# Long filter's windows of v by TensorE transposes, short filter as diagonal products, and a later start of GpSimd's statistics

### What is the reference?

```python
# attention part, per sequence: L = 512 tokens, D = 128 = 4 heads x 32, chunks of 32 tokens
q, k, v = (_short_conv(h @ W.T, conv_w) for ...)          # 4 taps, then silu
delta = _delta_rule(q, k, v, beta)                        # inverse of a 32x32 triangle per chunk, scan over 16 chunks
short = _fir_conv(v, fir_short_w)                         # causal, per channel, 3 taps
longp = _fir_conv(v, fir_long_w)                          # causal, per channel, 63 taps
paths = (short, longp, delta, v)
gate_in = concat([h] + [stats(p) for p in paths])         # mean and variance of each head's 32 values
probs = floor_and_normalise(softmax(gelu(gate_in @ w1) @ w2))
out = rmsnorm(sum(probs[i] * paths[i])) @ Wo.T            # then residual, a second norm and a second attention
```

### Which lines change?

TensorE transposes the 16 windows of v out of a padded tile (64 zero columns ahead of v) into four PSUM banks, and ScalarE copies them to the tile that the long filter reads; the way through HBM is gone, and the Toeplitz blocks are shifted by one row. The short filter becomes three accumulating products of diagonal matrices, which ScalarE makes from the identity, with shifted views of v; ScalarE copies the result. GpSimd's two additions are gone, and its statistics wait for the inverse.

```diff
-        kF, qF, vF = sb("kF", T), sb("qF", T), sb("vF", T)
+        kF, qF, vPast = sb("kF", T), sb("qF", T), sb("vPast", PAST + T)
+        vF = vPast[:, PAST:]
-        shTap = [shF, sb("sh1", T), sb("sh2", T)]
+        shDiag = sb("shDiag", SHORT * P)
+        WINDOW_BANKS = (2, 5, 6, 4)
 # SyncE
-                sp.dma_start(v_dram[0:LONG - 1, :], a["zeros"][0:LONG - 1, :]).then_inc(s("v_zeros_above"), 16)
-                sp.dma_start(v_dram[LONG - 1 + T:, :], a["zeros"][0:VROWS - (LONG - 1 + T), :]).then_inc(s("v_zeros_below"), 16)
...
-                sp.wait_ge(s("v_chunked"), 1)
-                for h in range(H):
-                    sp.dma_start(v_dram[LONG - 1:LONG - 1 + T, DH * h:DH * h + DH].rearrange("(c i) d -> i c d", i=C),
-                                 cm(p_val[V])[heads[h]]).then_inc(s("v_stored"), 16)
-                sp.wait_ge(s("v_stored"), 16 * H)
-                sp.wait_ge(s("v_zeros_above"), 16)
-                sp.wait_ge(s("v_zeros_below"), 16)
-                sp.dma_start(win[0:WIN, :].rearrange("p (c d) -> p c d", d=D),
-                             bass.AP(v_dram.tensor, 0, [[D, WIN], [C * D, NC], [1, D]])).then_inc(s("win_loaded"), 16)
 # TensorE, behind the modulation rows
+                pe.wait_ge(s("v_past_filled"), 1)
+                pe.wait_ge(s("v_ready"), 1)
+                pe.wait_ge(s("beta_taken"), 1)
+                pe.wait_ge(s("A_ready"), 1)
+                for n, b in enumerate(WINDOW_BANKS):
+                    for c in range(4 * n, 4 * n + 4):
+                        m = pe.transpose(bank[b][0:WIN, D * (c % 4):D * (c % 4) + D], vPast[:, C * c:C * c + WIN], ident)
+                    m.then_inc(s("windows_turned"), 1)
+
                 pe.wait_ge(s("q_ready"), 1)
-                pe.wait_ge(s("A_ready"), 1)
                 for c in range(NC):
                     for h in range(H):
                         m = pe.matmul(bank[7][heads[h], C * c:C * c + C], chunk(kF, c)[heads[h]], chunk(qF, c)[heads[h]], start=True, stop=True)
                 m.then_inc(s("kq_made"), 1)

+                pe.wait_ge(s("diagonals_ready"), 1)
+                pe.wait_ge(s("windows_taken"), len(WINDOW_BANKS))
+                for d in range(SHORT):
+                    m = pe.matmul(bank[6], cols(shDiag, d), vPast[:, PAST - d:PAST - d + T], start=d == 0, stop=d == SHORT - 1)
+                m.then_inc(s("short_made"), 1)
+
                 pe.wait_ge(s("q_ready"), 1)
                 for k in range(2):
...
                 busy(WARM[2], 1)
                 pe.wait_ge(s("toep_loaded"), 16)
-                pe.wait_ge(s("win_loaded"), 16)
+                pe.wait_ge(s("windows_taken"), len(WINDOW_BANKS))
 # ScalarE, behind k's norms
-                act.wait_ge(s("v_ready"), 1)
                 f = THIRD["fir_short"].start
-                for d, y in enumerate(shTap):
-                    act.activation(y[:], vF[:], ACT.Identity, scale=third[:, f + SHORT - 1 - d:f + SHORT - d]).then_inc(s("short_tap"), 1)
+                for d in range(SHORT):
+                    i = act.activation(cols(shDiag, d), ident, ACT.Copy, scale=third[:, f + SHORT - 1 - d:f + SHORT - d])
+                i.then_inc(s("diagonals_ready"), 1)
+                for n, b in enumerate(WINDOW_BANKS):
+                    act.wait_ge(s("windows_turned"), n + 1)
+                    act.activation(win[0:WIN, 4 * D * n:4 * D * n + 4 * D], bank[b][0:WIN, :], ACT.Copy).then_inc(s("windows_taken"), 1)
+
+                act.wait_ge(s("short_made"), 1)
+                act.activation(shF[:], bank[6], ACT.Copy).then_inc(s("short_ready"), 1)
 # GpSimd
+                pool.memset(vPast[:, 0:PAST], 0.0).then_inc(s("v_past_filled"), 1)
...
-                for d in range(1, SHORT):
-                    pool.wait_ge(s("short_tap"), d + 1)
-                    i = pool.tensor_tensor(shF[:, d:], shF[:, d:], shTap[d][:, 0:T - d], ALU.add)
-                    if d < SHORT - 1:
-                        steps.link(i)
-                i.then_inc(s("short_ready"), 1)
...
+                pool.wait_ge(s("inverse_ready"), 1)
                 statistics(V, "v_squared", 0)
 # host: the Toeplitz blocks
-        toep[i:i + LONG, :, i] = wl.T
+        toep[WIN - C - LONG + 1 + i:WIN - C + 1 + i, :, i] = wl.T
```

More of the change, by code:

```diff
@@ L23 @@
 WIN = 96
-VROWS = C * (NC - 1) + WIN
+PAST = WIN - C
 NPATH = 4
@@ L256, in build @@
         picks5 = [t[:].rearrange("p (r h s d) -> p r h s d", r=3, s=SLOTS, d=FD) for t in picks]
-        v_dram = nc.dram_tensor("v_padded", (VROWS, D), F32, kind="Internal").ap()
         slot_dram = nc.dram_tensor("qk_slots", (TURNED[0], 2, SLOTS, FD * FH, P), BF16, kind="Internal").ap()
@@ L1507, in arrange @@
     for i in range(C):
-        toep[i:i + LONG, :, i] = wl.T
+        toep[WIN - C - LONG + 1 + i:WIN - C + 1 + i, :, i] = wl.T
     taps = np.stack([f[f"attn_{k}conv_w"].T for k in "qkv"]).reshape(1, 3 * TAPS * D)
-    shared = dict(second=second, taps=taps, third=third, fourth=fourth, toep=toep.reshape(WIN, D * C), narrow=narrow.reshape(NROWS, 3 * D), zeros=np.zeros((LONG, D), np.float32))
+    shared = dict(second=second, taps=taps, third=third, fourth=fourth, toep=toep.reshape(WIN, D * C), narrow=narrow.reshape(NROWS, 3 * D))
     cores = []
```

### What did one profiled run look like?

One profiled execution on the slowest core, in us unless ns is written; L12 is line 12 of the kernel. 1 busy time (PEld: TensorE's weight loads), 2 busy tenths in 40 slices (PEclk: granted clock), 3 DMA queues, 4 the chain that ended last, 5 costly groups with the idle time before them and its releaser, 6 DMA issues.

```text
span 136.3 us, 4138 instructions; the slowest of 8 cores (131.8 to 136.3 us)
## 1 busy us (share of the span) xinstructions
PE 103.0 (76%) x1715; PEld 74.2 (54%) x1716; DVE 86.2 (63%) x304; ACT 56.5 (41%) x135; POOL 43.6 (32%) x78
## 2 busy tenths in 40 slices
PE   6789999991355854865848984634697988999993
PEld 6767643690354743744635853523495776246772
DVE  0644999999994644188596678658697949112021
ACT  3354111960004524515732944752333231777340
POOL 4134300079988889999000000000037000000000
PEclk9999888888655555555555555555556666688888
DMA  4799987326000000000000112534000000000011
GB/s 126 199 233 305 226 228 225 49 81 149 5 5 5 5 2 5 7 0 5 0 7 0 38 42 48 131 81 98 0 0 2 5 0 0 0 0 5 0 38 38
DMA packets 11842, 8.16 MB, mean 60 GB/s; under 512 B 8432, under 2 KB 10960, under 8 KB 11600
## 3 DMA queue, kind: packets, MB, share of 16 engines
q1 hardware_dynamic: 11536, 7.48, 22.2%
q10 hardware_dynamic: 288, 0.43, 1.1%
HBM read 6.60 MB, written 1.34 MB: 58 GB/s over the span
## 4 chain that ended last, share of the span: by engine, by line
PE 44%; DVE 27%; DMA 12%; issue 9%; ACT 5%; SPq 2%; DVEq 0%
DMA early<-in_taps 5%; DMA shared<-v_padded 4%; PE psum L670 4%; PE psum L744 4%; DVE mx_tile L1348 3%; PE psum L597 3%; DMA v_padded<-paths 3%; PE psum L498 3%; PE psum L541 3%; PE psum L572 3%; PE psum L607 3%; PE psum L749 3%; PE psum L776 2%; DVE prod L1276 2%; PE psum L759 2%
## 5 line engine op out<-in xcount | busy, mean ns | idle before, releaser
L1097 POOL TENSOR_TENSOR base<-h,fourth 128x512 f32<-128x512 f32 x1 | 1.3, 1263 | 36.3 <-DVE h L1315 36.3
L468 PE MATMUL psum<-constants 128*128 128x128 f32 x62 | 10.9, 350 | 1.1 <-POOL constants L1015 1.1
L468 PEld LDWEIGHTS psum<-constants 128*128 128x128 f32 x62 | 10.4, 260 | 1.8 <-POOL constants L1015 1.1
L1348 DVE TENSOR_REDUCE mx_tile<-psum 128x2 f32<-128x512 f32 (+4 forms) x16 | 9.9, 648 | 1.9 <-PE psum L694 1.9
L997 ACT ACTIVATE shared<-psum 128x512 f32<-128x512 f32 (+1 forms) x16 | 8.1, 570 | 5.0 <-PE psum L744 3.0
L694 PE MATMUL psum<-early 96*128 96x128 bf16 (+3 forms) x41 | 7.3, 306 | 3.1 <-DVE mx_tile L1348 1.7
L541 PE MATMUL psum<-shared 96*32 96x16 f32 x256 | 3.7, 212 | 6.6 <-issue 3.6
L581 PE MATMUL psum<-uC,kC 32*32 32x32 f32 x120 | 5.2, 245 | 4.6 <-DVE uC L1216 3.2
L488 PE MATMUL psum<-hT,early 128*128 128x512 f32 (+3 forms) x16 | 8.7, 704 | 0.0
L358 ACT ACT_TABLE_LOAD x6 | 7.7, 1283 | 1.7 <-PEq L1523 1.7
L541 PEld LDWEIGHTS psum<-shared 96*32 96x32 f32 x256 | 3.4, 139 | 7.0 <-issue 7.0
(11 more groups left out here) (245 smaller groups left out, 280.9 us busy)
## 6 DMA issues: line engine op xcount, KB each, us to landing
shared<-in_toep SPq DMA_DIRECT2D x1, 1536.0 KB, 14.0
fourth<-in_fourth SPq DMA_DIRECT2D x1, 1098.0 KB, 16.5
early<-in_taps SPq DMA_DIRECT2D x3, 256.0 KB, 6.5
shared<-v_padded SPq DMA_DIRECT2D x1, 768.0 KB, 6.1
third<-in_third SPq DMA_DIRECT2D x1, 711.5 KB, 10.9
early<-qk_slots SPq DMA_DIRECT2D x3, 192.0 KB, 3.1
qk_slots<-parts SPq DMA_DIRECT2D x4, 96.0 KB, 2.3
second<-in_second ACTq DMA_DIRECT2D x1, 289.0 KB, 4.7
```

Of the source, the lines that this page charges most:

```text
L468: pe.matmul(bank[to][:, 3 * P:], constants[:, 0:P], constants[:, 0:P], start=True, stop=True)
L1348: dve.tensor_reduce(mx3[:, t - 1, ns[0]:ns[-1] + 1], bank[MAX_BANKS[i]][:, 0:keys * len(ns)].rearrange("p (m k) -> p m k", k=keys), AX, AL ...
```

### How long did it take before?

| | before |
|---|---|
| time, median of 3 runs | 137.13 us (136.4 to 140.52) |
| profiled execution, its own time | 138.11 us |
| its span (slowest core, core 4) | 136.3 us |
| spans of the 8 cores | 131.8 to 136.3 us |
| PE busy | 103.0 us (76%) |
| DVE busy | 86.2 us (63%) |
| ACT busy | 56.5 us (41%) |
| POOL busy | 43.6 us (32%) |
| chain that ended last, by engine | PE 44%, DVE 27%, DMA 12%, issue 9%, ACT 5% |
| store of v / load of the windows, us to landing | 2.7 / 6.1 |

### What was expected?

The scan's start was taken as bound by VectorE's inverse and TensorE's long filter, with GpSimd's statistics close behind; long filter and statistics push the first tile's delta statistics 1 to 2 us later, giving 138.6 us, range 136.2 to 141.0.

### Did it help?

The edit cost 3.7% of the run time.

The change makes the kernel slower: 141.53 us (median of 4 runs, 141.19 to 142.8) against 138.01 us in the runs beside it, a ratio of 1.0366 (95% interval 1.0243 to 1.0489). The ratio compares fast executions alone and leaves out two of the four before (138.9 and 140.52 us), so by it the change costs 5.0 us and not the 3.5 us between the medians. The profiled execution took 141.19 us, its slowest core (core 5) 139.4 us, the cores 136.0 to 139.4 us.

A forecast was written before the change was run, and what follows sets the result against it.

The forecast's parts named there:

- two chains: TensorE's long filter and GpSimd's statistics, both pushing the first tile's delta statistics 1 to 2 us later.
- GpSimd's later statistics of v, the long and the short path: GpSimd before the scan: statistics begun at 37.3 end near 55, a microsecond after they were read before.
- TensorE's longer work ahead of the long filter: TensorE: transposes 2.2 us, three products 3.6, ScalarE's copies 0.8; long filter starts near 37.7 instead of 34.1.
- 1.9 us to spare: GpSimd's statistics before the change: they end at 52.2, 1.9 us before VectorE reads them at 54.1.
- the forecast's own delay of GpSimd: GpSimd's statistics, waiting for the inverse, end near 55 instead of 52.2.
- The inverse was to come forward: VectorE's inverse, without GpSimd's work beside it, comes some 3 us earlier, to about 37.3.
- GpSimd's statistics were to end some 18 us behind the inverse: GpSimd's statistics with gate signs: 20.4 us before, 2.5 us less for v's part and a wait.
- The long filter was to start 3.6 us and end 1.5 us later: TensorE's long filter: starts near 37.7 instead of 34.1, one gap of about 1.6 us less, ends near 43.
- the forecast's slow case: Long filter keeps both gaps, starts at 38, ends past 45; scan 3.5 us late, 141 us. Slower by over 2%: 0.26.
- the wait for ScalarE's copies of the windows: TensorE ahead of the long filter: some 0.8 us until ScalarE has copied the windows.
- The forecast's prices: TensorE's added work: 0.14 us per 128-column transpose pass, 1.2 us per product over 512 columns.
- One gap: TensorE's long filter: of two gaps charged to issue, 3.6 us together, one of about 1.6 us goes.

### Why was the prediction wrong?

The prediction was 138.6 us (136.2 to 141.0), within 2%; measured were 141.53 us, 3.7% slower. It expected two chains to push the first tile's delta statistics 1 to 2 us back: GpSimd's later statistics of v, the long and the short path, and TensorE's longer work ahead of the long filter. The first did push, by 3.2 us (from 37.1 to 40.3 us behind an early operation, "A" below), but the forecast gave it slack that was not there; the second did not become later at all.

**The main cause of the loss is GpSimd's wait for the inverse.** With that one wait taken out the changed kernel took 137.24 us, 0.5% under the kernel before and not clear of noise; with that wait alone put into the kernel before it took 143.87 us, 4.1% over it. In the trace GpSimd idles 9.04 us at the wait. It gets back 2.8 us, since its two additions are gone, and 2.2 us, since v's statistics take 4.7 us instead of 6.9 now that they no longer run beside VectorE's inverse. The difference, some 4 us, is the distance by which its later work moved (end of its cast of the head masks: 42.4 us behind VectorE's scaling of k's products, "A", before, and 46.5 after, medians of eight cores; the cores reach A at different times, so distances are taken from it), and the end of the program moved by 3.9 us from A. Against the 5.0 us that the ratio gives, that leaves about a microsecond, which was not traced; the latest core's A came 0.4 us later in the profiled executions.

**The step that failed: GpSimd was given 1.9 us to spare before VectorE reads its statistics.** The distance between the last statistics and their first reader was read as slack, on the slowest core. But the same engine runs on without a gap into a 3.6 us cast, and an add of VectorE for the first tile's gate ended with that cast already before the change, on every core. It shows on core 2 of the kernel before, VectorE and GpSimd:

```profile
56.57 1.53 DVE L1254 TENSOR_TENSOR e<-lgC,third 128x16 f32<-128x16 f32 x1
```

```profile
54.48 3.60 POOL L1086 CAST early<-fourth 32x4096 bf16<-32x4096 f32 x1
```

The add ends at 58.10, the cast at 58.08. On the slowest core, whose page was read, this hardly showed, as the add came only a quarter of a microsecond before the cast's end (58.46):

```profile
58.23 0.27 DVE L1254 TENSOR_TENSOR e<-lgC,third 128x16 f32<-128x16 f32 x1
```

```profile
54.87 3.59 POOL L1086 CAST early<-fourth 32x4096 bf16<-32x4096 f32 x1
```

On the other cores the statistics ended 0.2 to 1.6 us before they were read, at 36.2 to 37.7 us behind A, but the second tile's delta statistics began at 45.9 on every one: whatever the scan gained was lost again at the cast. So GpSimd had no slack, and its delay of 4.1 us went to the end almost whole (3.9). Without the slack, the forecast's own delay of GpSimd (its statistics ending near 55 instead of 52.2) would have meant a loss of nearly 3 us instead of 1 to 2.

Two more runs show the cast as the second half of the chain. With GpSimd's operations on the gates' signs moved behind the statistics, these were read 3.8 us earlier than with the change, but the cast, which still ended at 46.6, stopped the next products of VectorE (4.04 us instead of 0.80), and the kernel took 140.19 us. With the cast put off to the end of GpSimd's work as well, the second tile's delta statistics began at 45.3, earlier than before the change (45.9); the kernel still took 139.66 us, since the cast stopped another operation of VectorE there (1.54 us instead of 0.42).

The Trainium skill, "SBUF — State Buffer", section "Who interferes with whom", says that a VectorE instruction with two inputs in SBUF contends with a GpSimd instruction that reads SBUF, and that the later one blocks until the first has finished. The traces agree: with the change the add of 16 elements, both of whose inputs are in SBUF, took 2.04 us and ended with the cast, while a subtraction with one input in PSUM took 0.19 us beside the same cast; with the cast moved later the add took 0.18 us.

**The inverse was to come forward by some 3 us: it was 2.3 us.** This came out of sums like the product of 512 elements that took 0.69 us instead of 1.63 without GpSimd beside it, but the inverse's last two transposes got no shorter (1.12 and 0.56 us before, 1.13 and 0.59 after).

**GpSimd's statistics were to end some 18 us behind the inverse: this held.** It was 17.9 us after. The start was later than forecast by the inverse's 0.8 us.

**The long filter was to start 3.6 us and end 1.5 us later: wrong, it ended earlier.** Behind A it started at 18.4 us on core 5 after and at 18.3 on core 4 before, and ended at 23.1 (41.09 in the timeline) instead of 25.5 (41.37); over the eight cores the medians of its end are 23.4 and 24.2. So the forecast's slow case, 141 us by a late long filter, lies near the measured time, but not for its reason. The added work was cheaper than forecast: 16 transposes 1.91 us, three products of 512 columns 2.81 us instead of 3.6, the fillers 2.84 instead of 3.38. Only the wait for ScalarE's copies of the windows, which was put at 0.8 us and which no row of the kernel before shows, was longer: 1.62. The granted clock goes with it, in the stretch from the middle of the inverse to the scan, on the core of each page, before and after:

```profile
core 4: us, PE busy (x) PEld busy (x) DVE busy (x) ACT busy (x) POOL busy (x), PEclk, DMA share, GB/s
...
28.00:42.90 14.90, 7.63 (x335) 7.06 (x334) 12.80 (x14) 2.89 (x10) 13.60 (x18) 0.66 0.23 56
```

```profile
core 5: us, PE busy (x) PEld busy (x) DVE busy (x) ACT busy (x) POOL busy (x), PEclk, DMA share, GB/s
...
30.00:42.60 12.60, 9.88 (x345) 7.42 (x343) 10.68 (x15) 3.95 (x11) 3.24 (x4) 1.00 0.01 4
```

After, TensorE was granted 1.00, its 2.4 GHz, over the whole stretch; before, with the 3.04 us wait for the windows and two gaps in it, 0.66. The forecast's prices came from a core that was granted 0.81 already ahead of that wait (27.7 to 31.1 us); on six of the other seven cores the fillers took 2.84 us before the change as well. On one of these, core 2, TensorE was granted 1.00 until it began to wait for the windows, ran nothing for 3.7 us, and was granted 0.50 in the long filter behind the wait. Over the eight cores the long filter was granted 0.50 to 0.65 before and 0.91 to 1.00 after. So the change also took away a fall of the clock, a gain that the forecast did not count. One gap of 1.82 us stayed in the long filter, as forecast. None of this reached the end, since VectorE had to wait for GpSimd behind it.

### What carries over to other kernels?

A wait that spares one engine a conflict delays everything behind it on the engine that waits: follow that engine's work to its last consumer, and take as slack only what all consumers leave, the silent ones too. An operation of VectorE that takes ten times what its size asks for, and ends with a long operation of GpSimd, is such a consumer, although no semaphore joins the two. Where one core of eight is read, look whether the distance that the forecast rests on is the same on the others.

### What did the runs show of the hardware?

- One GpSimd cast of 32 x 4096 elements, 3.6 us, stopped a different VectorE operation in each of four orders of the program: an add (2.04 us; 0.18 without the cast beside it), two products (4.04; 0.80), a norm (2.90; 0.43), a difference (1.54; 0.42). All four have both inputs in SBUF. Shifting the cast moved the stop each time and never removed it; splitting it into smaller pieces was not tried.
- In a stream of small products TensorE stops for up to 2.3 us, charged to issue, and before the change the two stops within the long filter lay 128 products and 128 weight loads apart. The Trainium skill, "Runtime: NRT & Kernel Launch", section "Instruction fetch mechanics", says that instructions are fetched in blocks of 256 and that crossing a block is mostly hidden; the distance agrees with the trace, the hiding does not: 2.04 and 1.55 us were lost there on core 4. That the fetch is what TensorE waits for at these stops is argued from the distance and was not tested.
